# An attention residual added by VectorE on the way out of PSUM, in a transformer block with 8 experts on one core

## The chip, the core and the metric

The kernel runs on one core of one Trainium2 chip. The metric is the device time of one execution in microseconds. Five engines take part, each with its own instruction queue that it works off in order: TensorE (PE, with its weight loads listed apart as PEld), VectorE (DVE), ScalarE (ACT), GpSimd (POOL) and SyncE (SP), which issues most of the DMAs. Engines wait for one another through semaphores.

## What is computed

16 sequences of 256 tokens with 128 features go through a block whose normalizations are modulated by a condition: first an attention with 16 heads of 8 features that has no softmax (its state is k^T v), then a mixture of 8 experts of which each token takes one.

```python
h = _layernorm(x, axis=-1) * (1 + ca) + sa
x = x + ga * _L0_attn_ref(h, Wq, Wk, Wv, Wu, Wo)
h = _layernorm(x, axis=-1) * (1 + cb) + sb
x = x + gb * _L0_ffn_ref(h, gate_w, w1, b1, w2, b2)
```

The change concerns the sum in the second of these lines: x + ga * (attention output times Wo). Its result, called x2, is the input of the second normalization, and it goes to the output, to which the expert stage later adds its rows.

## The kernel before

The program has two stages. The first is a pipeline over the 16 sequences ("batches"): in turn i (T0 to T23), step n works on batch i - n, as far as that is one of the 16. Each engine has a function `turn` that writes its instructions for one turn in a fixed order; turns 0 to 7 and 16 to 23 are written out, turns 8 to 15 are a loop of two laps of four turns, in which addresses and wait values come from registers. A batch is one tile of 128 partitions by 2 x 128 features. The second stage walks over 39 tiles of 128 tokens that have been sorted by expert through a table in DRAM, and adds the result to the output by indirect DMAs.

The order of the work in a turn is the order of the code, engine by engine. What the change and the prediction touch:

- TensorE. Step 3 computes k^T v into PSUM (L1049). Step 5 forms x2 in the PSUM tile `proj_ps`: a matmul of the identity with x (L1058) writes x there, and two matmuls with the gated, transposed attention output and Wo (L1061) accumulate on it. Behind them stand the matmul for k, v and u of step 2 (L1069), the transposes of step 7 (L1074), the rank matmuls of step 8 (L1080 to L1084), the attention of step 3 (L1090), and the router logits of step 7 (L1105), which wait until VectorE has counted the tokens of the batch before (L826).
- ScalarE. L588 normalizes x2 of step 7 with `shift` and `inv`, L599 is the exponential of the router, and L605 copies `proj_ps` to the SBUF tile `x2_sb` and signals `x2_done`. L609 (step 7), L614 and L615 (step 3) follow, then the next turn, which begins with a wait for `shift`.
- VectorE. Between other rows it runs a chain of eight links, `root`, to an inverse square root (`inv`, L728). Behind the last link come the row numbers of step 8 (L822, L825, L826), the first half of x2's statistics (L834, which waits for `x2_done`), a reciprocal (L839), `shift` (L842), the second half (L845), `row_no` (L849) and `gated` (L854), which waits for GpSimd's `gain`. The next turn begins with L735 and L742; L757 reads the logits.
- GpSimd. A turn is `gain` (L475, waits for `inv`), the modulated rows of step 7 (L488, L492, L495) and two scatters of step 8 into the table (L504), which wait for `row_no` and for the gate row that SyncE has fetched.
- SyncE. In each turn it waits for `x2_done` and stores x2 (L350), then fetches a gate row (L356). In T6, behind these, it issues the loads of the expert weights (L376, L379).

The profile writes names without their trailing numbers: `x2_sb` stands there as `x_sb`, `proj_ps` and all other PSUM tiles as `ps`.

Of the kernel before, what the change touches and what calls it, by code (L numbers as in the profile page):

```python
# [23 lines left out]
ALU = mybir.AluOpType  # L24
ACT = mybir.ActivationFunctionType
# [5 lines left out]
T = SEQ // P  # L31
# [13 lines left out]
RING = 4  # L45
# [70 lines left out]
def adaln_block(nc, x, Wq, Wk, Wv, Wu, Wo, gate_w, w1, b1, w2, b2, c, wmod, out):  # L116
# [5 lines left out]
    with ctx:  # L122
# [10 lines left out]
        ident = sb("ident", [P, P])  # L133
# [35 lines left out]
        wo_gate = sb("wo_gate", [P, BATCHES, D])  # L169

        x_sb = sb("x_sb", [P, BATCHES, T, D])
# [22 lines left out]
        x2_sb = sb("x2_sb", [P, RING, T, D])  # L194
# [22 lines left out]
        start = sb("start", [P, EXPERTS])  # L217
# [33 lines left out]
        proj_ps = ps[:, 6, 0:SEQ]  # L251
# [35 lines left out]
        wo_done, proj_ready, x2_done = sem("wo_done"), sem("proj_ready"), sem("x2_done")  # L287
        x2_stored = [sem(f"x2_stored{s}") for s in range(RING)]
# [233 lines left out]
        def _(sc):  # L522
# [33 lines left out]
            def turn(t):  # L556
# [3 lines left out]
                if t.live(2):  # L560
                    b, s = t.b(2), t.slot(2)
# [4 lines left out]
                if t.live(3):  # L566
                    b, s = t.b(3), t.slot(3)
# [6 lines left out]
                if t.live(5):  # L574
                    b, s = t.b(5), t.slot(5)
                    sc.wait_ge(gatedT_ready, b + 1)
                    nc.scalar.activation(gatedT[:, s % PAIR, :], gatedT_ps, ACT.Copy).then_inc(gatedT_done, 1)  # L577
                if t.live(2):
                    b, s = t.b(2), t.slot(2)
# [3 lines left out]
                if t.live(7):  # L583
                    b, s = t.b(7), t.slot(7)
# [11 lines left out]
                if t.live(8):  # L596
                    b, s = t.b(8), t.slot(8)
                    sc.wait_ge(logit_d_done, b + 1)
                    nc.scalar.activation(probs[:, s, :, :], logit_d[:, s, :, :], ACT.Exp).then_inc(probs_done, 1)  # L599
                if t.live(5):  # L600
                    b, s = t.b(5), t.slot(5)
                    sc.wait_ge(proj_ready, b + 1)
                    if not (isinstance(b, int) and b < RING):
                        sc.wait_ge(x2_stored[s], 16 * (t.lap(5) + 1))
                    nc.scalar.activation(x2_sb[:, s, :, :].rearrange("p t d -> p (t d)"), proj_ps, ACT.Copy).then_inc(x2_done, 1)  # L605
                if t.live(7):
                    b, s = t.b(7), t.slot(7)
                    sc.wait_ge(xn2T_ready, b + 1)
# [2 lines left out]
                if t.live(3):  # L611
                    b, s = t.b(3), t.slot(3)
# [26 lines left out]
        def _(dve):  # L639
# [59 lines left out]
            def turn(t):  # L699
# [130 lines left out]
                    rest(3)  # L830
                if t.live(5):

                    dve.wait_ge(x2_done, b5 + 1)
                    nc.vector.bn_stats(st2[:, 0, :], x2_sb[:, s5, 0, :])  # L834
                if t.live(8):
# [145 lines left out]
        def _(pe):  # L981
# [6 lines left out]
            for n, j in enumerate((0, 1, 3, 4)):  # L988
                last = nc.tensor.matmul(ps[:, 2, n * BATCHES:(n + 1) * BATCHES], wmod_sb[:, j * D:(j + 1) * D], c_silu[:, :],
                                        start=True, stop=True)  # L990
# [45 lines left out]
            def turn(t):  # L1036
                if t.live(2):
                    b, s = t.b(2), t.slot(2)
# [4 lines left out]
                if t.live(3):  # L1043
                    b, s = t.b(3), t.slot(3)
# [6 lines left out]
                if t.live(5):  # L1051

                    b, s = t.b(5), t.slot(5)
                    if isinstance(b, int) and b == 0:
                        pe.wait_ge(wo_done, 1)
                    else:
                        pe.wait_ge(x2_done, b)
                    nc.tensor.matmul(proj_ps, ident[:, :], x_sb[:, bass.ds(b, 1), :, :].rearrange("p o t d -> p (o t d)"), start=True, stop=False)  # L1058
                    pe.wait_ge(gatedT_done, b + 1)
                    for n in range(T):  # L1060
                        last = nc.tensor.matmul(proj_ps[:, n * D:(n + 1) * D], gatedT[:, s % PAIR, n * P:(n + 1) * P],  # L1061
                                                wo_gate[:, bass.ds(b, 1), :].rearrange("p o d -> p (o d)"), start=False, stop=(n == T - 1))
                    last.then_inc(proj_ready, 1)
                if t.live(2):
                    b, s = t.b(2), t.slot(2)
# [4 lines left out]
                if t.live(7):  # L1070
                    b, s = t.b(7), t.slot(7)
# [4 lines left out]
                if t.live(8):  # L1076

                    b, s = t.b(8), t.slot(8)
# [6 lines left out]
                if t.live(3):  # L1085
                    b, s = t.b(3), t.slot(3)
# [5 lines left out]
                if t.live(2):  # L1092
                    b, s = t.b(2), t.slot(2)
                    nc.tensor.matmul(kvu_ps[:, 1, :], hT[:, s % PAIR, P:2 * P], wkvuT[:, :], start=True, stop=True).then_inc(kvu_ready, 1)  # L1094
                    nc.tensor.matmul(qT_ps, wqT[:, :], hT[:, s % PAIR, :], start=True, stop=True).then_inc(qT_ready, 1)
                if t.live(7):
                    b, s = t.b(7), t.slot(7)
# [9 lines left out]
                if t.live(4):  # L1107
                    b, s = t.b(4), t.slot(4)
# [67 lines left out]
```

## Time and profile before

| | us |
|---|---|
| runs of the kernel, lowest, median, highest of 3 | 230.19, 231.83, 231.97 |
| execution profiled: span from the first to the last instruction | 231.7 |
| busy in that span: TensorE, VectorE, ScalarE, GpSimd | 184.7, 141.2, 138.6, 144.2 |

The page of the profile gives no time around the span. Its busy times are sums over stages that differ: up to about 139 us the pipeline runs, behind it the expert stage. PEclk is the clock that TensorE was granted, as a share of 2.4 GHz: 1.00 is that level, 0.50 is 1.2 GHz, and values between them are mixtures over a stretch. In the timeline a merged row (x2 and more) gives the sum of its instructions, and the brackets tell how long the engine had been idle and what ended that. The chain of waits follows the work that ended last, back from the end.

### The profile page before, as it was taken

To read this page: it belongs to the slowest core of one execution; us is meant where nothing else is said; L and a number is where in the kernel's file an instruction comes from. 1 tells how busy PE (TensorE), PEld (TensorE's weight loads), DVE (VectorE), ACT (ScalarE), POOL (GpSimd) and SP (SyncE) were. 2 spreads that over 40 slices of the span, in tenths; PEclk is the share of its full clock that TensorE was granted. 3 is DMA by queue.
4 is the path that set the end of the run, shared out by engine and by line. 5 is a ranking of instruction groups with operands and counts; after the bars stand their busy time and mean duration, and the time that the engine had idled before them with its cause. 6 is when DMAs were issued, how large, how long until landed. Compare 5 with 4: busy or idle time off the path is not lost.

```text
span 231.7 us, 6167 instructions
## 1 busy us (share of the span) xinstructions
PE 184.7 (80%) x1279; PEld 156.0 (67%) x1280; DVE 141.2 (61%) x812; ACT 138.6 (60%) x445; POOL 144.2 (62%) x169
## 2 busy tenths in 40 slices
PE   1888109999976999998875359999999999999910
PEld 1445008677755777777664249999989999999800
DVE  1776015889957599999999973675343443444300
ACT  2345403898883788899764437665666665666600
POOL 7260081145628667788777584888777777887850
PEclk9999755999995899999977557999999999999985
DMA  5458974159982223353363876247775565533200
GB/s 173 138 134 134 250 271 149 32 208 340 274 144 78 84 72 91 88 93 106 103 87 101 109 214 175 68 38 125 129 128 115 94 101 93 79 34 26 23 1 0
DMA packets 32408, 27.24 MB, mean 118 GB/s; under 512 B 3768, under 2 KB 29936, under 8 KB 32384
## 3 DMA queue, kind: packets, MB, share of 16 engines
q1 hardware_dynamic: 24624, 19.45, 35.2%
q0 software_dynamic: 7472, 7.39, 16.8%
q8 instruction: 8, 0.13, 0.3%
q10 hardware_dynamic: 288, 0.13, 0.2%
q14 instruction: 16, 0.13, 0.2%
HBM read 17.44 MB, written 9.97 MB: 118 GB/s over the span
## 4 chain that ended last, share of the span: by engine, by line
PE 49%; DVE 19%; issue 9%; DMA 9%; POOL 5%; ACT 4%; DVEq 1%; POOLq 0%; SPq 0%; ACTq 0%
PE ps L1021 16%; PE ps L1032 14%; DMA modB<-mod_rows 6%; PE ps L1069 3%; PE ps L1049 3%; PE ps L1061 2%; PE ps L1058 2%; PE ps L1008 2%; POOL wo_gate L457 2%; ACT xn L563 2%; DMA wmod_sb<-in_L_wmod_dram 2%; DVE shift L842 2%; POOL out_dram L465 2%; DVE top_no L768 1%; DVE place L822 1%
## 5 line engine op out<-in xcount | busy, mean ns | idle before, releaser
L465 POOL DMA_INDIRECT out_dram<-res,dst_no x39 | 61.0, 1565 | 16.1 <-issue 13.3
L545 ACT ACTIVATE actT<-ps,b1T 128x128 f32<-128x128 f32 x156 | 44.7, 367 | 26.5 <-PE ps L1021 25.4
L504 POOL DMA_INDIRECT row_table<-rows,row_no x32 | 32.1, 1002 | 20.1 <-DVE row_no L849 12.7
L1021 PE MATMUL ps<-tT,w_tile 128*128 128x128 f32 x312 | 43.1, 284 | 0.5 <-DVE w_tile L917 0.4
L1032 PE MATMUL ps<-w_sb,actT 128*128 x312 | 42.1, 278 | 0.5 <-DVE res L927 0.5
L1021 PEld LDWEIGHTS ps<-tT,w_tile 128*128 128x128 f32 x312 | 39.6, 199 | 1.3 <-issue 1.0
L1032 PEld LDWEIGHTS ps<-w_sb,actT 128*128 128x128 f32 x312 | 38.0, 192 | 1.1 <-issue 0.9
L917 DVE COPY w_tile<-w_sb 128x512 f32 x36 | 15.8, 438 | 16.6 <-issue 15.1
L475 POOL TENSOR_TENSOR gain<-silu_u,inv 128x256 f32<-128x256 f32 x16 | 10.1, 630 | 24.0 <-DVE inv L728 23.9
L925 DVE TENSOR_TENSOR dst_no<-got,skip 128x1 uint32<-128x1 f32 x39 | 6.2, 159 | 25.1 <-PE ps L1034 21.8
L1111 PE MATMUL ps<-ident,gated 128*128 128x128 f32 x32 | 7.6, 323 | 17.0 <-DVE gated L854 16.4
L854 DVE TENSOR_TENSOR gated<-att_sb,gain 128x256 f32<-128x256 f32 x16 | 8.8, 547 | 14.7 <-POOL gain L475 14.7
L563 ACT ACTIVATE xn<-x_sb,shift,inv 128x128 f32<-128x128 f32 (+1 forms) x32 | 14.0, 488 | 5.4 <-DVE shift L842 5.3
L577 ACT ACTIVATE gatedT<-ps 128x256 f32<-128x256 f32 x16 | 6.4, 398 | 17.8 <-PE ps L1111 17.8
L1069 PE MATMUL ps<-wkvuT,hT 128*128 128x384 f32 x32 | 15.7, 575 | 1.4 <-ACT hT L581 1.2
L588 ACT ACTIVATE xn<-x_sb,shift,inv 128x128 f32<-128x128 f32 x32 | 14.3, 509 | 4.0 <-DVE shift L842 4.0
L1111 PEld LDWEIGHTS ps<-ident,gated 128*128 128x128 f32 x32 | 3.8, 157 | 18.6 <-DVE gated L854 18.4
L1105 PEld LDWEIGHTS ps<-gate_sb,h2T 128*128 128x128 f32 x64 | 10.5, 215 | 8.5 <-issue 6.4
L1105 PE MATMUL ps<-gate_sb,h2T 128*128 128x8 f32 x64 | 9.7, 261 | 7.5 <-DVE ends L826 7.5
L495 POOL TENSOR_TENSOR rows<-h_part,modB 128x256 f32<-128x256 f32 x16 | 13.5, 841 | 0.3
L1094 PE MATMUL ps<-wkvuT,hT 128*128 128x384 f32 x32 | 13.7, 510 | 0.0
L927 DVE SCALAR_TENSOR_TENSOR res<-ps,got 128x128 f32<-128x128 f32 x39 | 13.4, 344 | 0.0
(179 smaller groups left out, 443.8 us busy)
## 6 DMA issues: line engine op xcount, KB each, us to landing
got<-row_table SPq DMA_DIRECT2D x39, 129.0 KB, 2.3
modB<-mod_rows SPq DMA_DIRECT2D x1, 2048.0 KB, 20.7
out_dram<-x_sb SPq DMA_DIRECT2D x16, 128.0 KB, 2.2
rows<-mod_rows SPq DMA_DIRECT2D x16, 128.0 KB, 5.4
w_sb<-in_L_ffn_w_dram SPq DMA_DIRECT2D x1, 2048.0 KB, 11.0
w_sb<-in_L_ffn_w_dram SPq DMA_DIRECT2D x4, 512.0 KB, 11.7
row_table<-got POOLq DMA_DIRECT2D x4, 258.0 KB, 13.3
modB<-mod_rows SPq DMA_DIRECT2D x1, 1024.0 KB, 14.7
```

Source lines behind the costliest of these rows:

```text
L465: nc.gpsimd.indirect_dma_start(out=out_rows, out_offset=bass.IndirectOffsetOnAxis(ap=dst_no[:, s:s + 1], axis=0), in_=res[:, s, :], in_off ...
L495: nc.gpsimd.tensor_tensor(rows[:, s, :, ROW_H:ROW_H + D], h2_part[:, :, :], modB[:, bass.ds(b, 1), D:2 * D].to_broadcast([P, T, D]), ALU.a ...
L504: nc.gpsimd.indirect_dma_start(out=table, out_offset=bass.IndirectOffsetOnAxis(ap=row_no[:, s, n:n + 1], axis=0), in_=rows[:, s, n, :].bit ...
L545: last = nc.scalar.activation(actT[:, s, ch * P:(ch + 1) * P], hid_ps[:, k % PAIR, ch * P:(ch + 1) * P], ACT.Gelu, bias=b1T[:, bass.ds(e * ...
L563: nc.scalar.activation(xn[:, s % PAIR, n, :], x_sb[:, bass.ds(b, 1), n, :].rearrange("p o d -> p (o d)"), ACT.Identity, scale=inv[:, ip, L ...
L588: nc.scalar.activation(xn2[:, s % PAIR, n, :], x2_sb[:, s, n, :], ACT.Identity, scale=inv[:, ip, LN2_LO + n:LN2_LO + n + 1], bias=shift[:, ...
L917: nc.vector.tensor_copy(w1_tile[:, s, :], w1_sb[:, bass.ds(e * FF, FF)]).then_inc(w1_done, 1)
L1021: last = nc.tensor.matmul(hid_ps[:, k % PAIR, ch * P:(ch + 1) * P], w1_tile[:, s, ch * P:(ch + 1) * P], tT[:, s, :], start=True, stop=True)
L1032: nc.tensor.matmul(y, actT[:, s, ch * P:(ch + 1) * P], w2_sb[:, bass.ds(e * FF + ch * D, D)], start=(ch == 0), stop=False)
L1069: nc.tensor.matmul(kvu_ps[:, 0, :], hT[:, s % PAIR, 0:P], wkvuT[:, :], start=True, stop=True)
L1094: nc.tensor.matmul(kvu_ps[:, 1, :], hT[:, s % PAIR, P:2 * P], wkvuT[:, :], start=True, stop=True).then_inc(kvu_ready, 1)
L1105: last = nc.tensor.matmul(logit_ps[:, n, :], h2T[:, s % PAIR, n * P:(n + 1) * P], gate_sb[:, :], start=True, stop=True)
```

## The change

The identity matmul goes, and the two matmuls with Wo no longer accumulate on it. ScalarE's copy goes with its two waits. VectorE adds x, from SBUF, to `proj_ps`, writes `x2_sb`, and signals `x2_done`; this stands directly ahead of the first statistics of x2, which wait for it.

```diff
 (ScalarE, turn)
-                if t.live(5):
-                    b, s = t.b(5), t.slot(5)
-                    sc.wait_ge(proj_ready, b + 1)
-                    if not (isinstance(b, int) and b < RING):
-                        sc.wait_ge(x2_stored[s], 16 * (t.lap(5) + 1))
-                    nc.scalar.activation(x2_sb[:, s, :, :].rearrange("p t d -> p (t d)"), proj_ps, ACT.Copy).then_inc(x2_done, 1)
 (VectorE, turn)
                 if t.live(5):
 
+                    dve.wait_ge(proj_ready, b5 + 1)
+                    if not (isinstance(b5, int) and b5 < RING):
+                        dve.wait_ge(x2_stored[s5], 16 * (t.lap(5) + 1))
+                    nc.vector.tensor_tensor(x2_sb[:, s5, :, :].rearrange("p t d -> p (t d)"), proj_ps,
+                                            x_sb[:, bass.ds(b5, 1), :, :].rearrange("p o t d -> p (o t d)"), ALU.add).then_inc(x2_done, 1)
                     dve.wait_ge(x2_done, b5 + 1)
                     nc.vector.bn_stats(st2[:, 0, :], x2_sb[:, s5, 0, :])
 (TensorE, turn)
                         pe.wait_ge(x2_done, b)
-                    nc.tensor.matmul(proj_ps, ident[:, :], x_sb[:, bass.ds(b, 1), :, :].rearrange("p o t d -> p (o t d)"), start=True, stop=False)
                     pe.wait_ge(gatedT_done, b + 1)
                     for n in range(T):
                         last = nc.tensor.matmul(proj_ps[:, n * D:(n + 1) * D], gatedT[:, s % PAIR, n * P:(n + 1) * P],
-                                                wo_gate[:, bass.ds(b, 1), :].rearrange("p o d -> p (o d)"), start=False, stop=(n == T - 1))
+                                                wo_gate[:, bass.ds(b, 1), :].rearrange("p o d -> p (o d)"), start=True, stop=True)
```

How VectorE's instructions stand in a turn of the loop, from the row numbers of step 8 to `shift`; before:

```order
L822 TENSOR_TENSOR place<-ps,ends 128x16 [waits place_step]
L824 REGISTER_ALU
L825 TENSOR_TENSOR place<-place,onehot 128x16 [waits place_step]
L826 TENSOR_TENSOR ends<-ends,ps 128x8
L834 BN_STATS st<-x_sb 128x6 [waits x2_done]
L839 RECIPROCAL rows<-psum_w 128x2 [waits weight_step,scattered1]
L841 REGISTER_ALU
L842 SCALAR_TENSOR_TENSOR shift<-mean_var,inv 128x4 [waits root_step]
```

The same place after the change (line numbers are those of the changed file; the new row's first input is `proj_ps`, the second x):

```order
L816 TENSOR_TENSOR place<-ps,ends 128x16 [waits place_step]
L818 REGISTER_ALU
L819 TENSOR_TENSOR place<-place,onehot 128x16 [waits place_step]
L820 TENSOR_TENSOR ends<-ends,ps 128x8
L829 ISA [waits proj_ready]
L830 ISA [waits x2_stored0]
L830 TENSOR_TENSOR x_sb<-ps,x_sb 128x256
L833 BN_STATS st<-x_sb 128x6 [waits x2_done]
L838 RECIPROCAL rows<-psum_w 128x2 [waits weight_step,scattered1]
L840 REGISTER_ALU
L841 SCALAR_TENSOR_TENSOR shift<-mean_var,inv 128x4 [waits root_step]
```

Two wait instructions and the addition have come in ahead of the statistics; all else of VectorE keeps its order. On TensorE, in another turn of the loop, from k^T v to the matmul for k, v and u, before:

```order
L1049 MATMUL ps<-v_sb,k_sb 128x128 [waits att_done,v_done]
L1049 MATMUL ps<-v_sb,k_sb 128x128
L1058 ISA [waits x2_done]
L1058 MATMUL ps<-x_sb,ident 128x256
L1061 ISA [waits gatedT_done]
L1061 MATMUL ps<-wo_gate,gatedT 128x128 x2
L1066 REGISTER_ALU
L1069 MATMUL ps<-wkvuT,hT 128x384 [waits silu_done,hT_done]
```

And after:

```order
L1048 MATMUL ps<-v_sb,k_sb 128x128 [waits att_done,v_done]
L1048 MATMUL ps<-v_sb,k_sb 128x128
L1059 ISA [waits gatedT_done,x2_done]
L1059 MATMUL ps<-wo_gate,gatedT 128x128 x2
L1064 REGISTER_ALU
L1067 MATMUL ps<-wkvuT,hT 128x384 [waits silu_done,hT_done]
```

The identity matmul is gone, and its wait for the x2 of the batch before has joined the wait for `gatedT`.

## Rows read from the trace of the kernel before

**Rows 1.** Busy us by stretch; last columns: PEclk, DMA share, GB/s.
```profile
70.00:78.00 8.00, 6.28 (x28) 5.29 (x29) 5.12 (x34) 2.79 (x8) 6.51 (x11) 0.57 0.24 86
89.50:95.20 5.70, 5.46 (x36) 4.09 (x35) 5.51 (x39) 5.00 (x16) 4.48 (x7) 1.00 0.39 94
117.30:123.30 6.00, 3.57 (x21) 2.96 (x20) 5.68 (x32) 2.60 (x8) 5.53 (x10) 0.72 0.66 100
```

**Rows 2.** Timeline of T13, VectorE and GpSimd: start us, us, engine, line.
```profile
88.61 0.63 POOL L475 TENSOR_TENSOR gain<-silu_u,inv 128x256 f32<-128x256 f32 x1 [0.72 <-DVE inv L728]
88.63 0.17 DVE L822 TENSOR_TENSOR place<-ps,ends 128x16 f32<-128x16 f32 x1
88.84 0.43 DVE L825 TENSOR_TENSOR place<-place,onehot 128x16 f32<-128x16 f32 x1
89.20 0.73 POOL L488 TENSOR_TENSOR h_part<-xn,modB 128x256 f32<-128x256 f32 x1
89.27 0.28 DVE L834 BATCH_NORM_STATS2 st<-x_sb 128x6 f32<-128x128 f32 x1
89.53 0.41 DVE L842 SCALAR_TENSOR_TENSOR shift<-mean_var,inv 128x4 f32<-128x4 f32 x1
90.10 1.03 POOL L495 TENSOR_TENSOR rows<-h_part,modB 128x256 f32<-128x256 f32 x1
90.14 0.41 DVE L854 TENSOR_TENSOR gated<-att_sb,gain 128x256 f32<-128x256 f32 x1
```

**Rows 3.** Single lines: count, ns least/median/most, first and last start.
```profile
L1058 PE MATMUL ps<-x_sb,ident x32: 379/382/634, 36.1 to 124.9; 128*128 128x256 f32 x16, 128*128 x16
L777 DVE SCALAR_TENSOR_TENSOR silu_u<-tanh_u,ps x16: 410/414/422, 16.5 to 115.1; 128x256 f32<-128x256 f32 x16
```

**Rows 4.** Chain of waits (start us, us, piece): identity matmul of T5 and T11.
```profile
36.28 0.85 PE ps L1058 x2
...
73.69 0.85 PE ps L1058 x2
```

**Rows 5.** Timeline of T6, ScalarE and VectorE.
```profile
43.75 0.38 ACT L605 ACTIVATE x_sb<-ps 128x256 f32<-128x256 f32 x1 [0.41 <-PE ps L1061]
43.78 0.20 DVE L728 SCALAR_TENSOR_TENSOR inv<-err,guess 128x36 f32<-128x36 f32 x1
```

**Rows 6.** Timeline of T16, VectorE and GpSimd.
```profile
104.84 0.17 DVE L814 TENSOR_REDUCE psum_w<-probs 128x2 f32<-128x16 f32 x1 [0.18 <-ACT probs L599]
...
106.66 0.73 POOL L495 TENSOR_TENSOR rows<-h_part,modB 128x256 f32<-128x256 f32 x1
...
106.79 0.87 DVE L854 TENSOR_TENSOR gated<-att_sb,gain 128x256 f32<-128x256 f32 x1
```

**Rows 7.** Timeline of T18 and T19, VectorE and GpSimd.
```profile
117.38 0.72 POOL L488 TENSOR_TENSOR h_part<-xn,modB 128x256 f32<-128x256 f32 x1
117.63 0.75 DVE L854 TENSOR_TENSOR gated<-att_sb,gain 128x256 f32<-128x256 f32 x1
...
121.66 1.25 DVE L825 TENSOR_TENSOR place<-place,onehot 128x16 f32<-128x16 f32 x1
...
123.89 0.41 DVE L854 TENSOR_TENSOR gated<-att_sb,gain 128x256 f32<-128x256 f32 x1
```

**Rows 8.** Timeline of T21, VectorE.
```profile
130.60 0.17 DVE L742 TENSOR_SCALAR nrm<-mean_var 128x4 f32<-128x4 f32 x1
130.85 0.25 DVE L757 MAX8 top<-ps 128x8 f32<-128x8 f32 x2
```

**Rows 9.** Timeline of SyncE's queue, T6 and T7: expert weights, gate row.
```profile
45.59 12.56 SPq L379 DMA_DIRECT2D w_sb<-in_L_ffn_w_dram  x4
...
60.09 0.46 SPq L356 DMA_DIRECT2D rows<-mod_rows  x1
```

**Rows 10.** Timeline: GpSimd's scatter of T9, VectorE's row numbers of T11.
```profile
67.75 1.00 POOL L504 DMA_INDIRECT row_table<-rows,row_no  x1 [4.98 <-DVE row_no L849]
...
77.36 0.17 DVE L822 TENSOR_TENSOR place<-ps,ends 128x16 f32<-128x16 f32 x1 [2.07 <-PE ps L1084]
```

## Prediction

> **What bounds the kernel now.** I read the busy times by stretch first, then the chain of waits, then the timeline of single turns. Before the expert stage begins, near 139 us, the program is a pipeline of 24 turns (T0 to T23); a step with delay n is live in turns n to n+15, so the changed step 5 runs 16 times, in T5 to T20. The expert stage behind it is the same instructions in the same order, so the change is worth what it moves the end of the turns. In a full turn VectorE is busy for 5.51 of 5.70 us, TensorE looks as busy (5.46), ScalarE has 0.7 us free [rows 1]. A busy TensorE here includes matmuls that queue; the timeline of T13 shows who waits: VectorE runs from its `inv` to the next without waiting for TensorE, and the only time it loses is to GpSimd [rows 2]. So in T12 to T15 VectorE is the bound, and the change takes work from the two engines that have some to spare and gives it to the one that has none. In three other places TensorE or a DMA ends last, and there the change can gain.
>
> **Prices.** Removed on TensorE: one 128x256 matmul (two passes that overlap), 16 times, 0.38 us each pass in the median [rows 3], and 0.85 us for both on the chain of waits at half clock [rows 4]. Removed on ScalarE: a copy of 0.38 us [rows 5]. Added on VectorE: a 128x256 addition with one operand in PSUM. It doesn't occur before. The nearest row has the same shape and also one PSUM operand: 0.41 us, 410 to 422 ns over 16 times [rows 3]. Below I bound it by the 0.27 us that are left of `gated` (L854, same shape) once GpSimd has let it go [rows 6], above by the 0.87 us of that same instruction when held [rows 6]. I take 0.41, plus 0.04 us until the first statistics can start, since they wait for all of x2: 0.45 us between L826 and L834.
>
> Is the addition itself held by GpSimd? T13 answers: L825, L842 and L854 read two SBUF tensors. L825 ends at 89.27, just behind the end of `gain` (88.61 + 0.63 = 89.24), and L842 at 89.94, just behind L488 (89.20 + 0.73 = 89.93). L822, which reads PSUM and one SBUF tensor, starts 0.02 us after `gain` and takes its 0.17 us beside it; L834, one SBUF tensor, runs 0.28 us beside L488 [rows 2]. So the addition should run beside GpSimd unhindered, at 0.45 us. The Trainium skill ("SBUF — State Buffer", Who interferes with whom) states the same lock: a VectorE instruction with two SBUF inputs contends with a GpSimd instruction that reads SBUF, one with at most one SBUF input doesn't, and the loser waits for the whole instruction. By that rule alone one would book 0.45 us a turn and be done; but the lock also decides what comes behind the addition.
>
> **T12 to T15, four turns, +2.20.** In T13 all of `shift` and `gated` move back. L842 started at 89.53 and was held until 89.93, so 0.45 us more let it start at 89.98, unheld, and end some 0.2 us later than before (it takes 0.14 to 0.17). That is still 0.12 us ahead of GpSimd's L495 (90.10). L854 moves by the same 0.2, from 90.14 to about 90.34. Before, 0.04 us behind L495's start, it got through (0.41 us) and L495 paid (1.03 instead of 0.73 us) [rows 2]. In T16, 0.13 us behind L495, it lost and took 0.87 us [rows 6]. At 0.24 us behind it will lose: L495 ends at 90.10 + 0.73 = 90.83, `gated` 0.27 later at 91.10 instead of 90.55. That is 0.55 us on the engine that bounds the turn; GpSimd waits for `inv` anyway, ScalarE and TensorE wait for VectorE. Four turns of the same pattern: 2.20. If `gated` still got through, the cost would be 0.2 a turn; if `shift` fell behind L495 too, 0.93 (first rival).
>
> **T16 to T20, +0.77.** In T16 and T17 `gated` was held already, until L495's end; the 0.45 us go into that wait, and in T16 VectorE had waited 0.18 us for `probs`, which being late swallows: -0.18 [rows 6]. In T18 `gated` (117.63) sits behind L488; with the addition it falls behind the next one. Part of that is lost again in T19, where L825 is held 1.25 us in any case, behind `gain` and L488. I enter T18 and T19 together with the 0.45 us on T19's `gated` (123.89) and 0.2 us of what T18 leaves: +0.65, between 0.2 and 1.5 [rows 7]. In T20 nothing holds the addition and the statistics end 0.45 us later; L742 goes from 130.60 to 131.05, L757, which waited for the logits until 130.85, can start about 0.1 behind it, 131.15: +0.30 [rows 8].
>
> **T5, T6 and T11, -1.10.** In T5 TensorE runs at half clock and the identity matmul stands in the chain with 0.85 us; VectorE waits behind it. T6's x2 was ready at 43.75 + 0.38 = 44.13. VectorE can start its addition a step behind the start of `inv` at 43.78, by an estimate of 0.1 us at 43.87, and end at 44.28, 0.15 later; with T5's gain the result stands 0.70 earlier [rows 4, 5]. This matters because SyncE stores x2 in T6 first and then issues the expert weights, whose descriptors stop it for 12.56 us; T7's gate row goes out at 60.09, and T9's scatter starts at 67.75 after 4.98 us of waiting [rows 9, 10]. The trace names `row_no`, which was long done; I read it as that gate row, queued behind the weights. So T5 and T6 shift everything from there by -0.70, and what T7 to T10 lose or gain vanishes in that wait. If the release isn't tied to the weights, this term is 0. In T11 TensorE is at half clock again [rows 1], VectorE waits 2.07 us for the ranks, and the identity matmul is 0.85 us of that chain [rows 4, 10]. Against it stand the 0.45 us: -0.40. Between T5 and T11 nothing is added for ScalarE: its copy stood beside waits for TensorE.
>
> **Sum.** -0.70 - 0.40 + 2.20 - 0.18 + 0.65 + 0.30 = +1.87 us. The execution profiled has a span of 231.7 us, 0.1 below the median of the runs shown, so I add to the median: 231.83 + 1.87 = 233.7 us, +0.8%.
>
> **Rivals.**
> Shift late as well. The margin of L842 before L495 is 0.12 us, and in the loop's turns two wait instructions of their own now stand in front of the addition. If they cost that much, L842 ends with L495 (90.83), `gated` starts near 91.07 and ends at 91.48: 0.93 a turn instead of 0.55, four times +0.38, and T16 and T17 no longer cover it, +0.38 each. 233.7 + 2.28 = 236.0. For it: the margin is thin; against: while L825 is held, the waits can be worked off.
> Gated gets through. Then a turn costs 0.2: 233.7 - 4 x 0.35 = 232.3. Against it is T16's row.
> The addition is free, faster. If VectorE's held time in front of `shift` takes all of it (say since TensorE's 0.4 us and more per turn bring ranks and `gain` forward and GpSimd's lock comes earlier with them), T12 to T20 cost nothing, T16's -0.18 remains, and T19's L825 may slip in ahead of `gain` and save up to its 1.08 us of waiting: 231.83 - 1.28 = 230.5 down to 229.5. The place is the order of `gain` and L825; it decides from 0.1 us on. For it: the chain passes through the identity matmul in several turns; against: in T13 `gain` hangs on VectorE's own `inv`.
> Clock falls. Longer turns with less matmul could bring TensorE to the half level within T12 to T15, as happened after 118 us, when turns held less work (granted clock 0.72 over that stretch, 1.00 in T13) [rows 1]. A turn's 4 to 5 us of matmul doubled for a stretch of 3 us costs about 1.5 us; two such: 236.7.
>
> **Chances.** Forecast 0.40 (its own range 232.6 to 234.6), shift late 0.24, gets through 0.12, free 0.14, clock 0.10. Within 1% (229.5 to 234.15, about what a measurement of this kernel can tell from no change): 0.24 of the forecast's 0.40, all of the 0.12, 0.06 of the 0.14: 0.42. Slower by more: 0.16 + 0.24 + 0.10 = 0.50. Faster by more: 0.08. The range 230.0 to 236.3 leaves out the lower end of the free case and most of the clock case.
>
> **What would show it.** Right: `gated` of T12 to T15 at 0.8 us or more with L495 back at 0.73; full turns of about 6.2 instead of 5.7 us; the expert weights issued about 0.7 us earlier and T9's scatter with them; the addition at 0.41 us beside L488. Wrong: full turns at 5.7 us or below (the lock took it), `shift` of 0.7 us or more (first rival), a granted clock under 1.00 before T17, or a scatter of T9 that doesn't move with the weights.

## The result, and the profile after

The changed kernel takes 235.54 us (median of 4 runs, 235.08 to 237.41), the kernel before 231.9 in the runs beside it: ratio 1.019, interval 1.012 to 1.026. In a second series (`f1_after_again` below) it is 1.015 times the kernel before (1.008 to 1.022), 233.64 us. Ratios are taken over the executions in the chip's faster state alone, medians over all, so the two can differ a little. The forecast had the sign and about half of the size or less: +1.87 us, against +4.4 and +3.5 by these ratios (of 231.9 and of the 231.0 us beside the second). The time lies inside the forecast's range, but not by the forecast's steps.

The windows of the changed kernel, T10/T11, T13 and T18/T19 (columns as in [rows 1]):

```profile
70.40:78.40 8.00, 6.31 (x28) 5.26 (x29) 5.99 (x39) 3.03 (x9) 6.49 (x11) 0.57 0.22 75
90.00:96.20 6.20, 5.14 (x34) 3.93 (x33) 5.97 (x39) 4.70 (x15) 4.13 (x7) 1.00 0.29 86
119.20:125.20 6.00, 2.99 (x19) 2.51 (x19) 5.58 (x34) 2.25 (x6) 4.33 (x8) 0.72 0.64 106
```

A full turn is 6.20 us long instead of 5.70, and VectorE fills 5.97 of it. The clock did not fall in T12 to T15 (1.00 in T13 above, and over 82.89 to 107.53 us), so that rival is out. T13 in the timeline, VectorE and GpSimd, to be laid beside [rows 2]:

```profile
89.07 0.63 POOL L475 TENSOR_TENSOR gain<-silu_u,inv 128x256 f32<-128x256 f32 x1 [1.26 <-DVE inv L722]
89.09 0.17 DVE L816 TENSOR_TENSOR place<-ps,ends 128x16 f32<-128x16 f32 x1
89.30 0.43 DVE L819 TENSOR_TENSOR place<-place,onehot 128x16 f32<-128x16 f32 x1
89.66 0.73 POOL L488 TENSOR_TENSOR h_part<-xn,modB 128x256 f32<-128x256 f32 x1
89.72 0.41 DVE L830 TENSOR_TENSOR x_sb<-ps,x_sb 128x256 f32<-128x256 f32 x1
90.44 0.14 DVE L841 SCALAR_TENSOR_TENSOR shift<-mean_var,inv 128x4 f32<-128x4 f32 x1
90.56 0.73 POOL L495 TENSOR_TENSOR rows<-h_part,modB 128x256 f32<-128x256 f32 x1
90.78 0.79 DVE L853 TENSOR_TENSOR gated<-att_sb,gain 128x256 f32<-128x256 f32 x1
```

This is the forecast's picture: the addition runs beside `h_part` at its full speed, `shift` comes unheld (0.14) just ahead of GpSimd's sum, `gated` starts 0.22 us behind that sum, loses, and the sum is back at 0.73. The addition (answer for its line, as [rows 3]) and its start in T6 behind `inv` ([rows 5]):

```profile
L830 DVE TENSOR_TENSOR x_sb<-ps,x_sb x16: 409/414/424, 36.9 to 131.9; 128x256 f32<-128x256 f32 x16
...
42.75 0.20 DVE L722 SCALAR_TENSOR_TENSOR inv<-err,guess 128x36 f32<-128x36 f32 x1
42.87 0.42 DVE L830 TENSOR_TENSOR x_sb<-ps,x_sb 128x256 f32<-128x256 f32 x1
```

T16, T18 and T19 ([rows 6, 7]), then T21 ([rows 8]):

```profile
108.82 0.73 POOL L495 TENSOR_TENSOR rows<-h_part,modB 128x256 f32<-128x256 f32 x1
109.14 0.69 DVE L853 TENSOR_TENSOR gated<-att_sb,gain 128x256 f32<-128x256 f32 x1
...
120.20 0.87 DVE L853 TENSOR_TENSOR gated<-att_sb,gain 128x256 f32<-128x256 f32 x1
...
124.39 0.18 DVE L819 TENSOR_TENSOR place<-place,onehot 128x16 f32<-128x16 f32 x1
125.96 0.87 DVE L853 TENSOR_TENSOR gated<-att_sb,gain 128x256 f32<-128x256 f32 x1
...
133.38 0.17 DVE L736 TENSOR_SCALAR nrm<-mean_var 128x4 f32<-128x4 f32 x1
133.50 0.25 DVE L751 MAX8 top<-ps 128x8 f32<-128x8 f32 x2
```

In T16 `gated` is held as before, until the sum ends. In T19 the row-number product L819 slips in front of `gain` (0.18 where [rows 7] has 1.25) and `gated` pays instead (0.87 for 0.41).

SyncE's queue, the scatter of T9 and the ranks of T11 ([rows 9, 10]):

```profile
44.74 13.50 SPq L379 DMA_DIRECT2D w_sb<-in_L_ffn_w_dram  x4
...
59.97 0.48 SPq L356 DMA_DIRECT2D rows<-mod_rows  x1
...
68.11 1.00 POOL L504 DMA_INDIRECT row_table<-rows,row_no  x1 [6.04 <-DVE row_no L848]
```

The weights went out 0.85 us earlier (forecast 0.70), but they stopped SyncE for 13.50 instead of 12.56 us, and the scatter came 0.36 us later, not 0.70 earlier.

The other surprise is behind T20. SyncE's queue there, first in the kernel before, then in the changed one:

```profile
127.00 0.36 SPq L350 DMA_DIRECT2D out_dram<-x_sb  x1
127.40 2.06 SPq L356 DMA_DIRECT2D rows<-mod_rows  x2
130.75 10.68 SPq L372 DMA_DIRECT2D got<-row_table  x10
```
```profile
132.31 0.36 SPq L350 DMA_DIRECT2D out_dram<-x_sb  x1
132.71 1.25 SPq L356 DMA_DIRECT2D rows<-mod_rows  x2
135.19 5.96 SPq L372 DMA_DIRECT2D got<-row_table  x6
```

And the changed kernel's chain of waits from there (start us, us, piece):

```profile
131.96 0.34 DVE x_sb L830
...
132.31 0.36 SPq L350
...
135.19 4.45 DMA got<-row_table
139.65 0.14 issue
139.78 0.45 PE ps L1007
```

In T20 VectorE makes x2 only behind the plan of the experts' tiles, where ScalarE made it while VectorE planned. SyncE waits for x2 to store it; behind the store stand two rows of the gate and the first fetch of expert rows, 3.77 us behind T20's row numbers (131.42) instead of 1.63 us (129.12); TensorE's first expert transpose waits for that fetch, and the ranks of T22 stand behind it on TensorE. VectorE's own part came as forecast: in T21 L751 starts 2.08 us behind T20's row numbers, where L757 stood 1.73 behind them in the kernel before ([rows 8]), +0.35 for +0.30.

The starts of VectorE's row numbers (L822 before, L816 after) cut the pipeline into stretches. us from one start to the other, in the first pair and in later traces in which nothing within the stretch is edited beyond the two kernels' difference:

| stretch | order of before: before / e2 / e5 / e6 | order of after: after / e1 / f1 / g3 | difference of the means |
|---|---|---|---|
| T8 to T11 | 22.74 / 20.22 / - / 21.35 | 23.33 / 20.66 / 21.23 / - | +0.3, scatter 2.7 |
| T11 to T16 | 27.98 / 29.76 / 28.70 / 30.20 | 30.66 / 30.90 / 31.02 / 30.90 | +1.7 |
| T16 to T20 | 23.78 / 23.79 / 23.76 / 23.78 | 23.89 / 23.92 / 23.94 / 23.93 | +0.14 |
| T20 to T22 | 7.86 / - / 8.83 / 7.86 | 9.38 / - / 9.29 / - | +1.15, +1.5 without e5 |

(e6 lacks the identity product and leaves x out of x2; "-" is where the run is edited. Of three more runs whose edits end with T19, f3 and f4 have 7.25 and 7.88 in the last line in the order of before, f5 9.02 in that of after.)

### The profile page after: what moved, and what is told of

Its sections match the earlier page's. It is cut to its first block, busy times and chain, and to the rows that moved or that the text cites. A ratio compares the mean times of both kernels' runs of the same rounds, so it can differ in the third digit from the quotient of the medians.

```text
span 235.6 us, 6117 instructions
## 1 busy us (share of the span) xinstructions
PE 180.6 (77%) x1247; PEld 152.4 (65%) x1248; DVE 146.9 (62%) x828; ACT 134.0 (57%) x429; POOL 142.2 (60%) x169
## 4 chain that ended last, share of the span: by engine, by line
PE 41%; DVE 22%; issue 11%; DMA 10%; ACT 5%; POOL 5%; DVEq 2%; SPq 1%; POOLq 0%; ACTq 0%
PE ps L1020 14%; PE ps L1031 14%; DMA modB<-mod_rows 6%; PE ps L1067 3%; PE ps L1007 2%; DVE x_sb L830 2%; POOL wo_gate L457 2%; PE ps L1059 2%; DMA got<-row_table 2%; DMA wmod_sb<-in_L_wmod_dram 2%; POOL out_dram L465 2%; DVE top_no L762 1%; ACT xn L563 1%; DVE place L816 1%; PE ps L1048 1%
## 5 line engine op out<-in xcount | busy, mean ns | idle before, releaser
L853 DVE TENSOR_TENSOR gated<-att_sb,gain 128x256 f32<-128x256 f32 x16 | 11.2, 701 | 14.0 <-POOL gain L475 14.0
L1067 PE MATMUL ps<-wkvuT,hT 128*128 128x384 f32 x32 | 15.9, 584 | 2.0 <-ACT hT L581 1.2
L603 ACT ACTIVATE h2T<-ps,modT 128x256 f32<-128x256 f32 x16 | 9.0, 561 | 13.0 <-PE ps L1072 13.0
L1059 PE MATMUL ps<-wo_gate,gatedT 128*128 128x128 f32 (+1 forms) x64 | 12.9, 332 | 3.9 <-ACT gatedT L577 3.6
L1059 PEld LDWEIGHTS ps<-wo_gate,gatedT 128*128 128x128 f32 x64 | 10.1, 224 | 6.6 <-issue 6.6
L1092 PE MATMUL ps<-wkvuT,hT 128*128 128x384 f32 x32 | 14.2, 529 | 0.0
```

The lines of the kernel that those rows point to most:

```text
L1067: nc.tensor.matmul(kvu_ps[:, 0, :], hT[:, s % PAIR, 0:P], wkvuT[:, :], start=True, stop=True)
```

## The experiments

Ratios are to the kernel before on the same chip, with the 95% interval in brackets. Turns are counted from row numbers to row numbers.

**Theory and rivals.** The changed kernel loses in two places: VectorE's turns T12 to T15 (order of `gated` and GpSimd's sum), and SyncE's queue in T20. Rivals: the length of the addition wherever it stands; GpSimd or the plan itself in T20; a gain on TensorE that is larger or smaller than entered.

**T20's store moved behind the fetches** (changed kernel):

```diff
-                if t.live(5):
+                if t.live(5) and not at(t, PLAN_TURN):
                     sp.wait_ge(x2_done, b + 1)
                     sp.dma_start(out_b[...], x2_sb[:, s, :, :]).then_inc(x2_stored[s], 16)
...
                         fetch(j, j)
+                if at(t, FETCH_TURN):
+                    sp.wait_ge(x2_done, b + 1)
+                    sp.dma_start(out_b[...], x2_sb[:, s, :, :]).then_inc(x2_stored[s], 16)
```

> The changed kernel, with one thing moved: in T20 the store of x2 leaves SyncE's queue at its old place and is issued in T21, behind the first three row fetches. Theory A (SyncE's in-order queue: the residual that VectorE now adds behind its plan work holds the store, and with it the two rows of the gate and the first fetch): the first fetch is issued at about 131 us or as soon as the plan is done, not at 135.19, T22's placement starts 1.5 to 1.7 us earlier, and the time falls by as much, to about 233.9. Theory B (the fetch waits for the plan, which VectorE itself makes later; the store only happens to stand before it): the fetch comes where it was, and the time stays within 0.3 us of 235.5. Theory C (the first transposes of the experts would be late anyway, by the clock or by the ranks): the fetch comes earlier, T22 does not.

233.12 us, 1.011 (1.006 to 1.017). The first fetch goes 2.94 us behind T20's row numbers (127.34 to 130.28) where the changed kernel has 3.77, and T20 to T22 takes 8.33 instead of 9.38 and 9.29. The ratio overlaps with those of the changed kernel, so the times alone do not show the gain; the trace does. Theory A, but for 1.0 of the 1.5 us. T21 to T22 is back at the 3.49 us of the kernel before. T20 to T21 takes 4.84 for 4.38, which is the addition's length on VectorE. In both, `inv` at the end of that stretch is held until GpSimd's second scatter is done. Scatter and `inv` in this run, then in the first trace of the changed kernel:

```profile
131.13 0.97 POOL L508 DMA_INDIRECT row_table<-rows,row_no  x1 [0.30 <-issue]
131.44 0.82 DVE L726 SCALAR_TENSOR_TENSOR inv<-err,guess 128x36 f32<-128x36 f32 x1
```
```profile
135.24 0.97 POOL L504 DMA_INDIRECT row_table<-rows,row_no  x1 [0.30 <-issue]
135.52 0.18 DVE L722 SCALAR_TENSOR_TENSOR inv<-err,guess 128x36 f32<-128x36 f32 x1
```

Where `inv` slips through (0.18), T20 to T21 takes 4.20 although the addition is there.

**The same wait put into the kernel before:**

```diff
+                    if at(t, PLAN_TURN):
+                        sp.wait_ge(ln2_step, 2 * b + 1)
                     sp.wait_ge(x2_done, b + 1)
```

> The kernel before, with one wait more: in T20 SyncE waits for VectorE's statistics of that turn before it issues the store of x2, as it does in effect where VectorE makes x2. No engine computes anything else than before. Theory A (SyncE's queue is where T22's 1.7 us come from): the first fetch goes from 130.75 to about 134 to 135 us, T22's placement from 136.98 to about 138.5, the time rises by 1.3 to 1.8 us to about 233.4. Theory B (T22's loss comes from VectorE's or GpSimd's own work in T20 and T21): the time stays at 231.9 within 0.4.

232.72 us, 1.011 (1.005 to 1.017). No engine has more work, yet the first fetch comes 3.99 us behind T20's row numbers instead of 1.63, and T20 to T22 takes 9.87 instead of 7.86. Theory A: SyncE's queue alone costs 2.0 us here (this wait ends a little later than the change's, 3.99 for 3.77).

**The addition moved up, between two row-number instructions** (changed kernel):

```diff
                     nc.vector.tensor_tensor(place[:, :, :], rank_ps, ...)
+                    dve.wait_ge(proj_ready, b5 + 1)
+                    nc.vector.tensor_tensor(x2_sb[:, s5, ...], proj_ps, x_sb[:, b5, ...], ALU.add).then_inc(x2_done, 1)
                     nc.vector.tensor_tensor(place1[:, :, :], place[:, :, :], onehot[:, s8, :, :], ALU.mult)
...
-                    dve.wait_ge(proj_ready, b5 + 1)
-                    nc.vector.tensor_tensor(x2_sb[:, s5, ...], proj_ps, x_sb[:, b5, ...], ALU.add).then_inc(x2_done, 1)
```

> The changed kernel, with VectorE's addition moved up: it stands between the row numbers (T8's part) and the product behind them, where in T12 to T15 VectorE waits behind GpSimd's gain product. Theory A (the 0.55 a turn are the price of the place, between the row numbers and the gated product, not of the addition): T12 to T15 turns fall from 6.2 to about 5.7 us, the start of T16's placement from 107.5 to about 105.4, the time from 235.5 to about 233.4; T22's loss stays, perhaps smaller by what the plan parts no longer stand before the addition in T20 (then 232 to 233). Theory B (0.42 us of a PSUM read by VectorE cost their length wherever they stand): turns stay near 6.1 and the time within 0.5 of 235.5. Theory C (the projection is not ready that early): VectorE waits for TensorE there, turns of 6.3 us and more, slower than 235.5.

235.84 us, 1.023 (1.017 to 1.028): none of theory A's gain. The timeline of T12:

```profile
80.66 0.42 DVE L818 TENSOR_TENSOR x_sb<-ps,x_sb 128x256 f32<-128x256 f32 x1 [0.16 <-issue]
81.00 0.65 DVE L831 TENSOR_TENSOR place<-place,onehot 128x16 f32<-128x16 f32 x1
...
81.92 0.62 DVE L848 SCALAR_TENSOR_TENSOR shift<-mean_var,inv 128x4 f32<-128x4 f32 x1
...
88.23 0.17 DVE L827 TENSOR_TENSOR place<-ps,ends 128x16 f32<-128x16 f32 x1 [1.57 <-PE ps L1089]
```

The row-number product misses the gap behind `gain` and is held by `h_part` (0.65), `shift` by the sum (0.62); the lock moved forward instead of going. The granted clock also fell to 0.57 in 84 to 88 us (T12 took 7.91 us), where `f1_after_again` has 1.00; why was not settled. T13 alone, which began behind a wait for TensorE's ranks, was not held and took 5.59 us.

**The addition alone** (kernel before; `spare` is read by nobody, identity product and copy stay):

```diff
                     dve.wait_ge(x2_done, b5 + 1)
+                    nc.vector.tensor_tensor(spare[:, :], proj_ps, x_sb[:, b5, ...], ALU.add).then_inc(spare_done, 1)
+                    dve.wait_ge(spare_done, b5 + 1)
```

> The kernel before with the identity product and ScalarE's copy kept, and beside them the addition of the change made by VectorE as well, at the place where the change has it, into a tile that nobody reads. So VectorE's part of the change alone, without the later signal to SyncE in T20 and without a gain on TensorE. Theory A: T12 to T15 cost their 0.55 a turn (2.2 in all), T18 and T19 some 0.4 to 0.7, T11 gives nothing back, T22 loses at most what the addition itself takes in T20 (0.4): 231.9 + 2.6 to 3.4, about 234.8. Theory B (all of the change's loss is VectorE's load): 231.9 + 3.6 + 0.4 for the missing gain in T11, about 236. Theory C (the loss came from the signal being late for others, not from VectorE's load): under 232.6.

231.79 us, 1.006 (1.002 to 1.011), about +1.5 us, between theory A's 2.6 and theory C's 0.7. T11 to T16 takes 31.19 us, as in the changed kernel, T20 to T22 7.70, as before. So the turns were dear as expected, which speaks against theory C, but the kernel before must pay part of that in its median already. The trace of `e2_before_store_waits`, whose VectorE and GpSimd are untouched up to T20, shows how, in T13 and T14:

```profile
86.98 0.72 POOL L497 TENSOR_TENSOR rows<-h_part,modB 128x256 f32<-128x256 f32 x1
87.02 0.97 DVE L856 TENSOR_TENSOR gated<-att_sb,gain 128x256 f32<-128x256 f32 x1
...
93.28 1.03 POOL L497 TENSOR_TENSOR rows<-h_part,modB 128x256 f32<-128x256 f32 x1
93.31 0.41 DVE L856 TENSOR_TENSOR gated<-att_sb,gain 128x256 f32<-128x256 f32 x1
```

Same code, same 0.03 to 0.04 us behind the sum: in one turn `gated` loses (0.97; the turn takes 6.29 us), in the next it wins (0.41; 5.64 us). In the four traces that have the order of before, 27 turns show this start; `gated` wins 17 and loses 10. The profile of [rows 2] happened to win all six.

**The changed kernel once more:**

> The changed kernel as it is, once more, so that its time and its trace stand beside the next three on one chip. In the first pair of profiles both kernels wait at T9 (the scatter at 67.75 and 68.11 us) and TensorE's granted clock is at its lower level right behind, while in three of the four experiments so far this wait ends near 65 us and the clock stays up. If the loss of the change is the sum of a dearer turn and a late fetch and nothing else, its time is 230.3 + 3.3 to 4.4, that is 233.6 to 234.7; if the changed kernel is also caught by the clock behind T9 more often than the kernel before, 235 to 236.

233.64 us, 1.015 (1.008 to 1.022), the first of the two cases: a dearer turn and a late fetch account for it.

**`gated` always second / always first** (kernel before):

```diff
+                    if t.live(7):
+                        dve.wait_ge(h2_done, t.b(7) + 1)
                     nc.vector.tensor_tensor(gated[...], att_sb[...], gain[...], ALU.mult).then_inc(gated_done, 1)
```
```diff
+                    if t.live(4):
+                        pool.wait_ge(gated_done, t.b(4) + 1)
                     nc.gpsimd.tensor_tensor(rows[:, s, :, ROW_H:ROW_H + D], h2_part[:, :, :], ...)
```

> The kernel before, with one wait more: VectorE's gated product waits for the signal of GpSimd's sum for the rows, so it always comes second, as it does in the changed kernel. Nothing else is touched, no addition stands on VectorE. Theory A (the 0.55 us a turn is the price of the order of these two, and the addition's own length is a smaller part): turns of about 6.2 us from T10 to T16, T12 to T15 cost 2.2 more, 230.3 + 2.2 = 232.5. Theory B (the order is open in the kernel before too: in one trace the product won at a start 0.04 us behind the sum's, in another it lost at the same 0.04): turns of 6.2 as well, but the median rises by only some 1.0 to 1.5, since many executions of the kernel before pay part of it already. Theory C (the price is the addition's length): under 231.

> The kernel before, with the opposite wait: GpSimd's sum for the rows waits for VectorE's gated product, so the product always comes first. Theory A of the run before (in most executions the product wins anyway): turns of 5.65 us throughout and no change of the time, 230.3 within 0.5. Theory B (the order is open): turns of 5.65 throughout, and 0.5 to 1.0 us faster, 229.3 to 229.8, unless GpSimd, which now starts its sum some 0.3 us later, becomes what the turn waits for; then turns of about 5.9 and 231 to 232.

Second: 234.34 us, 1.021 (1.014 to 1.027), slower than all its theories, with turns of 6.2 to 6.4; `gated` starts 0.13 us behind the sum's end there, and T16 to T20 takes 24.74 instead of 23.78. First: 230.12 us, 1.002 (0.998 to 1.007), no change: turns of about 6.0, not 5.65, while T16 to T20 takes 22.94. Its T13 shows why:

```profile
85.77 0.73 POOL L497 TENSOR_TENSOR rows<-h_part,modB 128x256 f32<-128x256 f32 x1 [0.74 <-DVE gated L856]
...
85.91 0.61 DVE L744 TENSOR_SCALAR nrm<-mean_var 128x4 f32<-128x4 f32 x1
```

The sum starts 0.65 us behind `gated` and now holds a later VectorE instruction until it ends, 0.61 instead of 0.23 us. That instruction reads a single SBUF tensor, so the prediction's reading, that only those with two are held, is too narrow. The same wait in the changed kernel, `f5_after_gated_first`:

> The changed kernel, with GpSimd's sum for the rows waiting for VectorE's gated product, so that the product, which the addition has pushed behind the sum, comes first again. Theory A (what the change lost in T12 to T15 is the order): turns of 5.8 to 5.9 us in place of 6.2, some 1.5 us faster than the changed kernel, about 232.1. Theory B (the lock only moves on: in the kernel before with the same wait VectorE's next short product with the mean took 0.61 in place of 0.23 us and turns were 6.0): turns of 6.1 to 6.3 and the time within 0.7 of 233.6. Theory C (GpSimd becomes what a turn waits for): turns above 6.3, slower than 233.6.

233.73 us, 1.015 (1.010 to 1.019), turns of 6.2, and again 0.61 us on that instruction. Theory B: a wait made by a semaphore only moves the lock on.

**Removal alone** (kernel before without the identity product):

```diff
-                    nc.tensor.matmul(proj_ps, ident[:, :], x_sb[:, b, ...], start=True, stop=False)
...
-                                                wo_gate[...], start=False, stop=(n == T - 1))
+                                                wo_gate[...], start=True, stop=True)
```

> The kernel before without its identity product and with ScalarE's copy kept: the gain side of the change alone. It leaves the residual x out of the sum. My forecast gives the product's absence 0.40 to 0.85 us in T11 where TensorE's clock is at its lower level, and nothing in T12 to T15, where VectorE sets the turn. Theory A: nothing to 0.9 us faster than 230.6, so 229.7 to 230.6. Theory B (TensorE is nearer to the path than I read): 2 us and more faster.

230.23 us, 0.999 (0.996 to 1.003): taking the product out is worth nothing that can be measured, 0.9 us at most. That is the change's gain side but for ScalarE's copy.

**T7's row of the gate ahead of the weights** (kernel before; `gate_row` holds the DMA of the row):

```diff
-                    sp.dma_start(rows[:, s, :, ROW_G:ROW_G + D], mod_dram[...]).then_inc(gate_put[s], 16)
+                    if not (isinstance(b, int) and b == 1):
+                        gate_row(b, s)
+                    if at(t, LOAD_TURN):
+                        gate_row(1, 1)
                 if at(t, LOAD_TURN):
                     load_experts()
```

> The kernel before, with T7's row of the gate issued in T6 ahead of the expert weights instead of behind them. This is the wait that my term for T5 and T6 moved by 0.70. Theory A (the row queues behind the weights on SyncE): T9's scatter no longer waits for it and starts at about 63 us; TensorE does not run dry behind it and its clock stays up through T10 and T11; those executions that stand there now gain 3 to 4 us, the others 1 to 2: median 228.5 to 229.5. Theory B (what is late is T8's row, or the transfers of the weights hold every small one in that stretch): the wait moves from T9 to T10 and the time stays within 0.5 of 230.3.

227.48 us, 0.986 (0.982 to 0.991). Scatter of T9 and window of T10 in that run; first the same scatter in `f1_after_again`, where the trace names what it waits for:

```profile
64.03 1.00 POOL L504 DMA_INDIRECT row_table<-rows,row_no  x1 [4.38 <-DMA rows<-mod_rows]
```
```profile
59.89 1.00 POOL L511 DMA_INDIRECT row_table<-rows,row_no  x1 [0.30 <-POOL rows L502]
...
64.00:69.60 5.60, 5.35 (x37) 3.94 (x36) 5.29 (x38) 4.94 (x16) 4.55 (x7) 1.00 0.48 155
```

Theory A: the scatter waited for the row behind the weights. With that wait gone T8 to T11 takes 17.85 us instead of 20 to 23, and the clock stays at its upper level through T10 (1.00).

**Both repairs of SyncE's queue in the changed kernel:**

> The changed kernel with the two repairs on SyncE's queue together: T7's row of the gate ahead of the expert weights, T20's store of x2 behind T21's first fetches. Nothing is done for VectorE's turns. If the parts add up, 233.6 - 3 (as the row did for the kernel before) - 0.5 to 1.5 (the store) = 229 to 230, faster than the kernel before and behind the kernel before with the row alone (227.5) by the 1.5 to 2.5 that VectorE's turns cost. If the changed kernel's loss sat on SyncE's queue altogether, 227.5.

229.78 us, 0.997 (0.994 to 1.000): the parts add up, and it stays 1.1% behind `e5_before_gate_first`; in the traces VectorE's turns T11 to T16 are the larger part of that (30.90 for 28.70).

**The order settled without a semaphore.** A fill of an unread tile on GpSimd ahead of the sum (128x128 elements, 0.20 us, in the kernel before; 128x384, 0.41 us, in the changed one):

```diff
+                    nc.gpsimd.memset(idle[:, :], 0.0)
                     pool.wait_ge(h2_step, b + 2)
                     nc.gpsimd.tensor_tensor(rows[:, s, :, ROW_H:ROW_H + D], h2_part[:, :, :], ...
```

> The kernel before with T7's row of the gate ahead of the weights (227.5 us in its run), and a fill of an unread tile on GpSimd in front of its sum for the rows, so that this starts some 0.15 us later and behind VectorE's gated product without any semaphore between the two. Theory A (0.04 us decide who waits, and 0.1 us settle it): the product takes 0.41 us in every turn from T11 to T16, the sum 1.0 or more, T11 to T16 take 28.0 us (28.7 in the run without the fill), 226.5 to 227.5. Theory B (as with the wait between them, the sum then holds VectorE's next short product): turns of 6.0, 228 and more.

> The changed kernel with a fill of an unread tile on GpSimd, some 0.4 us long, in front of its sum for the rows. The gated product, which the addition has pushed 0.2 us behind the sum's start, is then first again. Theory A (of the 0.55 a turn some 0.35 to 0.4 are the order of these two and the rest the addition's length): the product back at 0.41, the sum at 0.9 or more, turns of 5.8 to 5.9, T11 to T16 29.3 in place of 31.0, about 232 us. Theory B (the addition's length is the price, and the order only shows it): turns stay at 6.2 and the time at 233.6. Theory C (VectorE is held at its next product of two SBUF tensors instead): turns between 6.0 and 6.2, within 0.7 of 233.6.

> The changed kernel with all three repairs: T7's row of the gate ahead of the weights and T20's store behind the fetches (229.8 us in their run), and the fill in front of GpSimd's sum. If the fill gives back 1.5 in T11 to T16: 228.3, still not below the kernel before with the row alone (227.5). If the fill only moves the wait on: 229.8 within 0.7.

The changed kernel with the fill alone: 232.70 us, 1.013 (1.009 to 1.016). T13, `gated` and the sum:

```profile
86.77 0.42 DVE L855 TENSOR_TENSOR gated<-att_sb,gain 128x256 f32<-128x256 f32 x1
...
86.82 0.96 POOL L497 TENSOR_TENSOR rows<-h_part,modB 128x256 f32<-128x256 f32 x1
```

Turns of 5.52 to 6.00, T11 to T16 29.16 instead of 31.02, T16 to T20 23.31: theory A in the trace. The time fell by less than expected; its ratio overlaps with that of `f1_after_again`, so the two times alone do not show it. With both repairs beside the fill: 226.25 us, 0.983 (0.978 to 0.988), 1.5% below the run without the fill (0.983 against 0.997). The kernel before with the row and the fill: 223.86 us, 0.970 (0.963 to 0.976), the best of all:

```profile
81.42 0.20 POOL L502 MEMSET idle<- 128x128 f32 x1
...
81.57 0.41 DVE L863 TENSOR_TENSOR gated<-att_sb,gain 128x256 f32<-128x256 f32 x1
...
81.58 0.98 POOL L504 TENSOR_TENSOR rows<-h_part,modB 128x256 f32<-128x256 f32 x1
```

`gated` starts 0.01 to 0.02 us ahead of the sum in ten turns and wins ten times, T8 to T17; T11 to T16 takes 28.15, T16 to T20 22.61 instead of 23.76. Theory A, and more than it expected. Between this kernel and the changed one with everything repaired lie 1.4% (0.970 against 0.983): what is left of the change when both its places are mended.

## Why the prediction missed

By the starts of the row numbers the forecast has -1.55 us up to T11 (-0.70, and 0.85 of T11's chain), +2.47 from T11 to T16, +0.65 to T20 and +0.30 behind. The first pair has -0.49, +2.68, +0.11 and +1.52. Two terms were off by more than 1 us, the gain of T5 and T6 (1.06) and the loss in T20 (1.22); T16 to T20 erred the other way. That the time came to lie in the range is therefore in part luck: what happened in T20 stood in none of the rivals.

**T12 to T15, +2.20: the mechanism held, the base did not.** In the first pair the starts of T12 and T16 move apart by 2.26 us (82.96 to 105.34 before, 82.89 to 107.53 after), where the forecast had 2.20 - 0.18, and every row of T13 is where it was put. The Trainium skill ("SBUF — State Buffer", Who interferes with whom) says that issue order decides who blocks, for the whole instruction; the trace agrees where `gated` starts 0.13 us and more behind the sum (0.69 to 0.88 us, until the sum's end). The fill, which reads no SBUF, did not hold `gated`, which starts beside it in h1 and takes 0.41. But I took one trace's six wins at 0.04 us for the rule. They are a tie, 17 of 27, so the kernel before pays the 0.55 us in some turns already: over four traces each T11 to T16 differs by 1.7 us. Of that the fill recovers the order; what remains is T11 to T16 29.16 (h2) and 29.52 (h3, with one turn lost) against 28.15 (h1), 0.2 to 0.3 us a turn, near the forecast's 0.2 for "gated gets through".

**T16 to T20.** T16 and T17 did cover the addition, as forecast, and came out shorter (by 0.17 and 0.14 us). T18 cost more (5.76 us for 4.90), T19 gave 0.44 back when L819 slipped in ahead of `gain`, as the third rival had it: +0.14 in all over four traces each, where +0.65 stood (the -0.18 falls ahead of T16's row numbers).

**T20, +0.30: the step that failed.** I followed the moved signal to VectorE's next instructions ([rows 8]) and not to SyncE, which waits for the same signal ahead of two gate rows and the first fetch. ScalarE's copy in T20 stood beside VectorE's plan; the sum has no term for its removal, though what it fed was a queue. T20 to T22 grew by 1.5 us (1.15 with e5's longer stretch counted in). The same wait without any work costs the kernel before 1.1% (e2), and taking the store out of the queue gives 1.0 us of the 1.5 back (e1); the 0.5 that stays is near the +0.30 that the forecast had for VectorE.

**T5 and T6, -0.70: the second step, not met in the first pair and not measurable over several.** The weights did go out 0.85 us earlier, and the release is tied to them: in the six traces of before, after, e1, e2, f1 and e6 the scatter of T9 starts 21.1 to 23.4 us behind the issue of the first of the four transfers of `w_sb`. But these four stop SyncE 12.30 to 13.53 us in them (12.62 and 13.50 in the two traces of the changed kernel itself), so 0.7 us drowns in that; in the first pair the scatter came 0.36 us later, 1.06 off the forecast. The traces show how long the queue stops, not that descriptors are the reason, as the prediction has it. T8 to T11 can't show the term, as both its ends would move. From T5's `inv` to T11's row numbers before, e2 and e6 take 40.38, 37.13 and 38.16 us, after, e1 and f1 40.11, 37.12 and 38.01: 0.14 us less in the mean, with 3.3 us between executions. So a gain of 0.7 is neither shown nor excluded by the traces; the removal alone (0.999) leaves room for 0.9 at most.

**T11, -0.40.** From T10's `gated` to T11's `shift` the first pair gains 0.35 us (70.74 to 78.00 before, 71.10 to 78.01 after). That rests on a half clock behind T9's scatter, which both first profiles had (0.57 in the window of T10 and T11). In e1 and e2 the clock stays at 1.00 there, so the term depends on the execution. GpSimd's wait ahead of that scatter is 4.98 and 6.04 us in the first pair, 4.48 and 4.00 in e1 and e2, but also 4.38 in f1, whose clock fell for part of the stretch (0.72); what decides was not settled.

So the loss is two parts that were also made one by one: VectorE's addition alone 0.6% (e4), SyncE's wait alone 1.1% (e2), the removed product nothing (e6); 1.7% together, each with an interval of about half a per cent to either side, against 1.9 and 1.5% for the change in its two series.

Left open: the clock in `e3_add_under_gain`, and why T19's scatter landed late in `e5_before_gate_first`. The trace has SyncE waiting 2.7 us for it (1.2 in the kernel before) ahead of the second gate row, so the first fetch came 3.1 us behind T20's row numbers and T21 to T22 took 4.45 us.

## What to carry to other kernels

When an operation moves to another engine, list everyone who waits for its signal, the DMA queues above all: the later signal holds all that stands behind the waiting instruction, and what it holds may only be needed two stages on. Two instructions that hold each other up and start within 0.04 us of each other, as here, can be a tie: one trace shows one outcome, so count them over several traces, and price the change against the mean. Settle such a tie by giving the engine with time to spare something short to do first (0.20 us here, 3.0% together with the earlier gate row), not by a semaphore, which moved the wait to the next instruction.

## What the runs showed of the hardware

- A VectorE product of two SBUF tensors and a GpSimd sum whose starts differ by 0.03 to 0.04 us go either way: 0.41 and 1.03 us, or 0.97 and 0.72. With VectorE 0.01 to 0.06 us ahead it won every time in h1, h2 and h3; 0.01 us behind it won once (h2) and lost twice (h1, h3); 0.13 to 0.31 us behind, it lost every time in all traces.
- The fill does not hold `gated` (0.41 us beside it in h1). But ahead of T20's row numbers in h2 and h3 a conversion (CAST) on VectorE that begins 0.09 us before the fill ends only with the sum behind it, 1.21 us for 0.17 in f1.
- Four weight transfers issued from SyncE stop its queue for 12.30 to 13.53 us in six traces, and for 12.62 and 13.50 us in two traces of the same kernel.
- TensorE's granted clock behind T9's scatter is at 0.57 (70 to 78 us) in the first pair, whose scatter comes near 68 us, at 0.72 (66 to 72 us) in f1 with 64.03, and at 1.00 in e2 (65.34) and e5 (59.89). So a wait in front of TensorE can cost again through the clock, but it does not each time.
